# Scores pass: heads and weights turned by VectorE, softmax on a token's own 16 columns, score products in two halves of 32 features

**Profile.** How to read it: one execution, slowest core, us unless ns; L and a number is a source line. 1 busy time by engine, 2 the same in 40 slices (tenths; PEclk the granted TensorE clock), 3 DMA queues, 4 the chain that set the end, 5 groups by cost and what they waited for, 6 DMA issues and landing times. The chain is left out here.

```text
span 7093.6 us, 118134 instructions
## 1 busy us (share of the span) xinstructions
PE 6740.7 (95%) x32880; PEld 5395.7 (76%) x32881; DVE 4252.1 (60%) x5790; ACT 2327.4 (33%) x3591; POOL 1733.7 (24%) x2033
## 2 busy tenths in 40 slices
PE   5799999999999969999988999979999999999998
PEld 2578888878888858887876777757888888888886
DVE  8676666666676746666654433435655655665654
ACT  5232323222232225555552222222322222232322
POOL 0333333333333300000000000003434333343343
PEclk9899999999999979999999999989999999999999
DMA  8888897888988821111112222256666666667664
GB/s 288 191 176 174 168 193 156 179 173 169 193 176 184 177 80 46 49 47 44 50 64 98 106 103 106 106 136 177 178 172 181 168 173 171 176 176 182 179 179 127
DMA packets 589817, 1041.86 MB, mean 147 GB/s; under 512 B 42161, under 2 KB 444081, under 8 KB 577200
## 3 DMA queue, kind: packets, MB, share of 16 engines
q1 hardware_dynamic: 462464, 663.56, 38.2%
q0 software_dynamic: 108864, 344.03, 18.7%
q10 hardware_dynamic: 18432, 33.56, 1.3%
HBM read 756.83 MB, written 306.71 MB: 150 GB/s over the span
## 5 line engine op out<-in xcount | busy, mean ns | idle before, releaser
L744 POOL DMA_INDIRECT m_xg<-normalized_rows,m_x_at x1080 | 1107.2, 1025 | 474.5 <-issue 227.8
L76 PE MATMUL m_ps_g<-m_w_hi,m_x_hi 128*128 128x512 f32 x2112 | 861.3, 408 | 84.8 <-DVE m_x_lo L981 80.4
L76 PE MATMUL m_ps_o<-m_w_hi,m_m_hi 128*128 128x512 f32 x2112 | 841.9, 399 | 16.9 <-DVE m_m_lo L1018 11.5
L78 PE MATMUL m_ps_o<-m_w_hi,m_m_lo 128*128 128x512 f32 x2112 | 841.2, 398 | 0.0
L77 PE MATMUL m_ps_o<-m_w_lo,m_m_hi 128*128 128x512 f32 x2112 | 840.4, 398 | 0.0
L77 PE MATMUL m_ps_g<-m_w_lo,m_x_hi 128*128 128x512 f32 x2112 | 839.6, 398 | 0.0
L78 PE MATMUL m_ps_g<-m_w_hi,m_x_lo 128*128 128x512 f32 x2112 | 838.7, 397 | 0.0
L78 PE MATMUL m_ps_u<-m_w_hi,m_x_lo 128*128 128x512 f32 x2112 | 837.8, 397 | 0.0
L76 PE MATMUL m_ps_u<-m_w_hi,m_x_hi 128*128 128x512 f32 x2112 | 837.5, 397 | 0.0
L77 PE MATMUL m_ps_u<-m_w_lo,m_x_hi 128*128 128x512 f32 x2112 | 837.0, 396 | 0.0
L887 ACT CAST m_w_hi<-m_turned_gate_down 128x1024 fp32r<-128x1024 f32 x512 | 500.0, 1047 | 810.6 <-PE m_ps_o L78 702.8
(11 more groups left out here) (267 smaller groups left out, 12259.3 us busy)
## 6 DMA issues: line engine op xcount, KB each, us to landing
m_nat_gate_down<-n_L_ffn_gate_weight_dram SPq DMA_DIRECT2D x264, 512.0 KB
m_nat_up<-in_L_ffn_up_weight_dram SPq DMA_DIRECT2D x264, 512.0 KB, 13.7
m_nat_gate_down<-n_L_ffn_down_weight_dram SPq DMA_DIRECT2D x128, 512.0 KB, 15.2
turned_down_weights<-m_turned_gate_down SPq DMA_DIRECT2D x32, 2048.0 KB, 17.4
m_turned_gate_down<-turned_down_weights SPq DMA_DIRECT2D x32, 2048.0 KB, 8.7
attention_weights<-s_prob_t ACTq DMA_DIRECT2D x128, 256.0 KB, 2.1
v_prob_t<-attention_weights SPq DMA_DIRECT2D x32, 1024.0 KB, 5.7
m_xg<-normalized_rows,m_x_at POOLq DMA_INDIRECT x1080
```

What stands on the lines that cost most here:

```text
L76: nc.tensor.matmul(out, x_hi, w_hi, start=start, stop=False)
L78: return nc.tensor.matmul(out, x_lo, w_hi, start=False, stop=stop)
L744: nc.gpsimd.indirect_dma_start(xg[:, t.par, b * 256:(b + 1) * 256], None, self.xn.rearrange("n (a h) -> (n a) h", a=4), bass.IndirectOffse ...
```

**Starting point.**

| | before |
|---|---|
| median of 3 runs | 7090.95 us (7087.19 to 7096.11) |
| the profiled execution | 7095.32 us, its span 7093.6 us |
| scores pass, 3250 to 3350 us: PE, DVE, ACT busy | 100%, 67%, 54%, granted clock 1.00 |
| values pass, 3850 to 3950 us: PE, DVE, ACT busy | 98%, 38%, 27%, granted clock 1.00 |
| starts of successive 128x512 matmuls in a slot | 0.23 us apart |

**Computes.**

```python
q = (x @ wq.T).reshape(b, s, H, HD)          # H = 16 heads, HD = 64
k = (x @ wk.T).reshape(b, s, H, HD)
v = (x @ wv.T).reshape(b, s, H, HD)
q = apply_rope(q, inv_freq)
k = apply_rope(k, inv_freq)
scores = jnp.einsum('bshd,bstd->bsht', q, k) / jnp.sqrt(jnp.float32(HD))
weights = jax.nn.softmax(scores, axis=-1)
attn = jnp.einsum('bsht,bstd->bshd', weights, v)
return attn.reshape(b, s, HIDDEN) @ wo.T
```

**Change tried.** Scores pass: q and k are rotated as before and then transposed in 32x32 blocks by VectorE into `by_feature`, so that each quarter of the partitions holds features of 32 of the tile's tokens; a score product is two accumulating matmuls over 32 features each. VectorE multiplies the scores by a 0/1 mask and sums the eight column groups, which leaves a token's 16 columns; the softmax works on 128x256 for the whole tile, and the weights are spread to 128x512, transposed by VectorE and stored by SyncE's queue. TensorE's score slots follow projection slots 7, 8, 10 and 11. Values pass: the 128x512 weights are loaded, and VectorE expands them into the 128x2048 operand.

```diff
-            self.attn = dram("attention_weights", (NT, P, HEADS * P))
+            self.attn = dram("attention_weights", (NT, P, HEADS * Q))
...
+                SLOTS = {7: 0, 8: 1, 10: 2, 11: 3}
+
+                def scores(n, g, first=False):
+
+                        if g == 0:
+                            pe.wait_ge(features_done, n * 2 + 2)
+                        if not (first and g < 2):
+                            pe.wait_ge(masked, n * 4 + (g - 1))
                         for q in range(4):
...
+                            quad = slice(g * Q, (g + 1) * Q)
+                            at = slice(q * P, (q + 1) * P)
+                            for half in range(2):
+                                mm = nc.tensor.matmul(ps_b[g % 2][:, at], by_feature[0][quad, half, at],
+                                                      by_feature[1][quad, half, at], start=half == 0, stop=half == 1)
                         mm.then_inc(sc_done, 1)
...
+                def exp(n):
+                    act.wait_ge(shifted, n + 1)
+                    nc.scalar.activation(compact[:], compact[:], ACT.Exp, scale=HD ** -0.5).then_inc(exp_done, 1)
...
+                def features(n, m, turn):
+
+                    dve.wait_ge(turn, n + 1)
+                    if not (isinstance(n, int) and n == 0):
+                        dve.wait_ge(sc_done, n * 4)
+                    dst = by_feature[m][:]
+                    nc.vector.transpose(dst.rearrange("p two (s h) -> p h two s", h=HEADS),
+                                        qk[m][:].rearrange("p (h two f) -> p h two f", h=HEADS, two=2)
+                                        ).then_inc(features_done, 1)
+
+                def take(n, g):
+
                     dve.wait_ge(sc_done, n * 4 + (g + 1))
...
+                    nc.vector.tensor_tensor(own[:].rearrange("p (q c) -> p q c", q=4),
+                                            ps_b[g % 2][:].rearrange("p (q c) -> p q c", q=4),
+                                            mask[:].unsqueeze(1).to_broadcast([P, 4, P]), ALU.mult).then_inc(masked, 1)
                     dve.wait_ge(masked, n * 4 + (g + 1))
...
+                    nc.vector.tensor_reduce(compact[:, g * 4:g * 4 + 4, :],
+                                            own[:].rearrange("p (q t h) -> p q h t", q=4, h=HEADS), AX.X,
+                                            ALU.add).then_inc(reduced, 1)
+
+                def to_peak(n):
+                    dve.wait_ge(reduced, n * 4 + 4)
+                    nc.vector.tensor_reduce(peak[:], compact[:], AX.X, ALU.max).then_inc(soft, 1)
+                    dve.wait_ge(soft, n * 5 + 1)
+                    nc.vector.tensor_tensor(compact[:], compact[:], peak[:].unsqueeze(2).to_broadcast([P, HEADS, HEADS]),
+                                            ALU.subtract).then_inc(shifted, 1)
+
+                def weights(n):
+                    dve.wait_ge(exp_done, n + 1)
+                    nc.vector.tensor_reduce(total[:], compact[:], AX.X, ALU.add).then_inc(soft, 1)
+                    dve.wait_ge(soft, n * 5 + 2)
+                    nc.vector.reciprocal(total[:], total[:]).then_inc(soft, 1)
+                    dve.wait_ge(soft, n * 5 + 3)
+                    nc.vector.tensor_tensor(compact[:], compact[:], total[:].unsqueeze(2).to_broadcast([P, HEADS, HEADS]),
+                                            ALU.mult).then_inc(soft, 1)
...
+                    nc.vector.tensor_tensor(spread[:], compact[:].unsqueeze(2).to_broadcast([P, HEADS, 2, HEADS]),
+                                            two[:].unsqueeze(1).to_broadcast([P, HEADS, 2, HEADS]), ALU.mult
+                                            ).then_inc(soft, 1)
...
+                    nc.vector.transpose(prob_t[:], spread[:].rearrange("p g t h -> p (g t h)")).then_inc(prob_done, 1)
 
                 def tile(t, first=False, last=False):
-                    x_next = (lambda: None) if last else (lambda: x_parts(t.n + 1, 1 - t.par))
+                    n = t.n - 1
+                    if not first:
+                        rotate(n, 1, k_done, k_turn, isinstance(n, int) and n == 0)
+                        features(n, 1, k_turn)
                     if not last:
                         normalize(At(t.n + 1, t.half + t.par, 1 - t.par))
+                    if not first:
+                        take(n, 0)
+                        take(n, 1)
+                    if not last:
+                        x_parts(t.n + 1, 1 - t.par)
+                    if not first:
+                        take(n, 2)
+                        take(n, 3)
+                        to_peak(n)
                     rotate(t.n, 0, q_done, q_turn, first)
-                    if first:
-                        x_next()
-                    else:
-                        back(t.n - 1, x_next)
-                    rotate(t.n, 1, k_done, k_turn, first)
...
+                    features(t.n, 0, q_turn)
+                    if not first:
+                        weights(n)
...
+                def expand(n):
+                    dve.wait_ge(p_in, n * 16 + 16)
+                    if not (isinstance(n, int) and n == 0):
+                        dve.wait_ge(a_done, n * 2)
+                    for b in range(2):
+                        at = slice(b * 8, b * 8 + 8)
+                        nc.vector.tensor_tensor(prob_t[:, at, :, :].rearrange("p g (a t) h -> p g a (t h)", a=4),
+                                                blocks[:, at, :].unsqueeze(2).to_broadcast([P, 8, 4, Q]),
+                                                quad[:].unsqueeze(1).to_broadcast([P, 8, 4, Q]), ALU.mult
+                                                ).then_inc(p_done, 1)
...
                 def tile(t):
+                    expand(t.n - 1)
                     normalize(t.n + 1)
                     back(t.n - 1)
                     x_parts(t.n + 1, 1 - t.par)
                     residual(t.n - 1)
```

More of the change, by code:

```diff
@@ L52 @@
 PI_IN = 3.1415925
-NEVER = -3.0e38
 class At:
@@ L1130, in scores_pass @@
             turned = sb("turned", [P, BANK])
[L1131 to L1136, removed]
+            by_feature = [sb(f"{m}_by_feature", [P, 2, BANK]) for m in "qk"]
+            own = sb("own", [P, BANK])
+            two = sb("two", [P, 2, HEADS])
+            compact = sb("compact", [P, HEADS, HEADS])
+            peak = sb("peak", [P, HEADS])
             total = sb("total", [P, HEADS])
+            spread = sb("spread", [P, HEADS, 2, HEADS])
+            prob_t = sb("prob_t", [P, HEADS * Q])
             ps_x = self.ps(ctx, "s_ps_x", [P, DB, P])
@@ L1140, in scores_pass @@
             ps_b = [self.ps(ctx, f"s_ps_b{b}", [P, BANK]) for b in range(2)]
[L1141 to L1146, removed]
+            (xt_done, xhi_done, xlo_done, q_done, k_done, q_turn, k_turn, features_done, paired_done, sc_done,
+             masked, reduced, soft, shifted, exp_done, prob_done, pt_stored) = self.sems(
+                ctx, "s", "xt_done", "xhi_done", "xlo_done", "q_done", "k_done", "q_turn", "k_turn", "features_done",
+                "paired_done", "sc_done", "masked", "reduced", "soft", "shifted", "exp_done", "prob_done", "pt_stored")
             x_in = self.sems(ctx, "s", "x_in0", "x_in1")
-            pt_stored = self.sems(ctx, "s", "pt_stored0", "pt_stored1")
             x_tiles = self.x1.rearrange("(i p) h -> i p h", p=P)
             row = lambda a, n: a[n] if isinstance(n, int) else a[bass.ds(n, 1)].rearrange("o p h -> (o p) h")
-            GROUPS = HEADS
-            TB = 8
+            COPIES = 8
             block = ctx.enter_context(nc.Block())
@@ L1161, in load, with store, tile @@
                     sp.dma_start(xt[t.par][:], row(x_tiles, t.n)).then_inc(x_in[t.par], 16)
+                def store(n):
+                    sp.wait_ge(prob_done, n + 1)
+                    sp.dma_start(row(self.attn, n), prob_t[:]).then_inc(pt_stored, 16)
                 load(At.const(0), True)
                 load(At.const(1), True)
-                pairs(sp, 2, NT - 1, load)
-            def t_source(b):
-                return b // 4, b % 4 * 4
+                load(At.const(2))
+                def tile(t):
+                    load(At(t.n + 2, None, t.par))
+                    store(t.n - 1)
+                pairs(sp, 1, NT - 4, tile)
+                tile(At.const(NT - 3))
+                for n in range(NT - 3, NT):
+                    store(n)
+                sp.wait_ge(pt_stored, NT * 16)
             @block.tensor
@@ L1179, in turn_x @@
                     mm.then_inc(xt_done, 1)
[L1181 to L1192, removed]
-                        for q in range(4):
[L1194 to L1207, removed]
-                        mm.then_inc(sc_done, 1)
-                    else:
[L1210 to L1218, removed]
@@ L1235, in tile @@
                             mm.then_inc(k_done, 1)
-                        if not first:
-                            item(t.n - 1, s, isinstance(t.n, int) and t.n == 1)
```

(141 more changed lines are left out.)

**After the run.** Slower: a run takes 0.84% more time than it did.

| | before | after |
|---|---|---|
| median | 7091.79 us (7087.19 to 7100.41, 5 runs) | 7161.15 us (7135.34 to 7164.06, 5 runs) |
| ratio after to before | | 1.0084, 95% interval 1.0063 to 1.0106 |
| profiled execution, its span | 7095.32, 7093.6 us | 7161.15, 7159.4 us |
| first `x_lo` of the scores pass to first `x_lo` of the values pass | 1140.8 us | 1218.5 us |
| first to last `x_lo` of the values pass | 903.8 us | 889.0 us |

The kernel became slower. `x_lo` is the low part of a normalized tile, written once per tile by VectorE in both passes, so its first starts cut the two traces at the same places: the scores pass lost 77.7 us, the values pass gave back 14.8 us, and the rest adds 2.9 us, which makes the net of 65.8 us between the two spans.

A forecast was written before the change was run, and what follows sets the result against it. TensorE bounds the scores pass before the change; after it, a loop through VectorE was to set the tile. 7091 + 48 (scores pass) - 18 (values pass) gave about 7120 us, range 7060 to 7175 us.

The forecast's parts named there:

- TensorE alone gets shorter: Scores pass: dropped transposes save 5.3 us a tile, doubled score products add 4.2; TensorE's tile goes from 33.3 to 32.1 us.
- VectorE has a loop that sets the tile: Scores pass: a once-per-tile loop through VectorE takes 30.7 us plus two transposes, about 34.8 us, and sets the tile.
- taking the last group: Scores pass, VectorE: masking and compacting the scores after a tile's last score slot, 1.4 us.
- peak and shift: Scores pass, VectorE: the softmax's peak and shift after the last scores are compacted, 0.9 us.
- TensorE's part with hand-offs: Scores pass: turning x 0.9 us, slots 8 to 11 with three score groups 5.5 + 6.6, hand-offs 0.3.
- A transpose at a stride of 16 elements: Scores pass, VectorE: each strided transpose may take 1.8 to 2.2 us, where a contiguous 128x1024 one takes 1.21.
- The sum for the scores pass: Scores pass: a tile 1.5 us longer, times 32, makes 48 us more.
- The values pass returns some 18 us: Values pass: weights' load shrinks to a quarter, TensorE's 0.6 us waits go, VectorE's 2.4 us expansion fits; 18 us back.
- The way to the other side: Scores pass: strided writes cost VectorE nothing, 32-row products run shorter; tile 32.1 us, kernel about 7035; chance of faster 0.22.

**Why the prediction held its direction and missed more than half of the size.**

The main cause of the measured outcome: the change closes a loop through VectorE once per tile. VectorE takes a tile's last scores, does the softmax and the two rotations with their transposes, and normalizes the next tile; TensorE needs that normalized tile before it can get to the next last scores. The loop takes 34.66 us where TensorE's own work for a tile takes 32.3 us, and TensorE's wait in the loop also drops its clock in some tiles. The scores pass grew by 77.7 us; with TensorE kept busy through the wait by throwaway transposes it had grown by 36.9 us only. So about 37 us are the loop and about 41 us the clock. The values pass gave back 14.8 us.

Point by point:

- *TensorE alone gets shorter: twelve transposing slots of 0.44 us out, four groups of score products about 1.05 us longer each, 32.1 us per tile.* Right; the terms add up to 32.2. An undisturbed tile of 34.66 us less its two waits of 1.35 and 1.02 us leaves 32.3 us. A group of sixteen score records occupied 1.98 us by starts (forecast about 2.2).
- *VectorE has a loop that sets the tile: 30.7 us plus two transposes, about 34.8 us.* Right, and nearly so in each term: taking the last group 1.80 us (1.4 forecast, the term that was furthest off), peak and shift 0.80 (0.9), rotating q 4.09 (4.0), weights 2.61 (2.5), rotating k and normalizing 8.53 (8.6), TensorE's part with hand-offs 13.2 (13.3). The tile that was followed at the full clock took 34.66 us. That the loop is the cause, and not the doubled products, was tested from both ends: with the two transposes made contiguous (1.97 to 1.25 us each) the kernel took 7088.94 us, 0.15% under the kernel before; with half of one group's products left out, ahead of the wait, it took 7208.42 us, 1.5% over it.
- *A transpose at a stride of 16 elements takes 1.8 to 2.2 us.* Right, 1.97 us; the hint was ScalarE's copies at that stride.
- *The sum for the scores pass: 1.5 us x 32 = 48 us more.* This is the step that failed. It priced the longer tile at the full clock and put the cost of TensorE's waiting at nothing beyond the wait. TensorE, whose stretches in the pass read 100% busy before, now idles 1.35 to 1.6 us per tile for the normalized tile, and in some tiles the granted clock then read 0.50: 128x512 matmuls started 0.43 us apart in place of 0.23, for several microseconds. The Trainium skill, "TensorE: Matmul & The Clock Gate", section "Part 1: The HAM clock gate", says that the engine's activity decides between the two clock levels; the trace agrees, with 0.50 after a wait and 1.00 where the same wait was filled. Mean clocks over 2600 to 3700 us followed the wait: 0.95 with it, 0.99 with it filled, 0.91 with it made about 1 us longer. The term measured 77.7 us, of which some 37 are what the forecast meant and 41 were not in it. The 37 fall short of 48 because the tile before was put too short: counting copies gave 33.3 us, and 20 tiles of the trace give 33.57, so the loop is 1.1 to 1.2 us longer and not 1.5.
- *The values pass returns some 18 us.* Right in direction, 14.8 us in size: the load of the weights went from 1024 KB (5.7 us to landing) to 256 KB (2.9 us), the products no longer waited for it, and VectorE's 2.4 us of expansion fitted before use. This is read from the two traces, and no run changed it alone. The waits that went had been 21.0 us in the whole pass; where the other 6 us went was not shown.
- *The way to the other side: strided writes cost nothing, shorter products.* Neither happened, and the products with 32 rows cost about what those with 64 rows did, 0.25 us each (1.98 us for eight) against 0.27 (1.08 us for four).

The forecast of 7120 us was 29 us over the time before, the measured 7161.15 us is 69 us over it. It lies within the forecast range of 7060 to 7175 us partly by luck: the 41 us of the clock had no place in the sum, and the loop's 11 us too many made up for some of them. The runs after the change spread from 7135 to 7164 us, more than the others, and the mean granted clock of each run goes with its time: 0.976 and 0.975 in the two shortest (7135.34 and 7140.79 us), 0.973 and 0.972 in the three longest (7161.15 to 7164.06 us). With the wait filled, six runs lay within 7 us of each other at 0.978 or 0.979. So the clock's part differs from run to run, and the 41 us are those of the profiled run, the median one. Why the clock falls in some tiles and not in others stays open.

Only a change of order was needed to turn the loss into a gain: with normalizing moved one round earlier, into a stretch where VectorE idled, the kernel took 7074.95 us, 0.37% under the kernel before (0.22% to 0.51%), with all of the changed work in it. TensorE's wait for the normalized tile was gone in that run, and the clock stayed at 1.00.

**What to carry to other kernels.**

When work moves from the bounding engine to one with idle share to spare, don't add up the shares: follow one item once around, through every engine until the same instruction of the next item, and compare that length with the bounding engine's own time. If it is longer, the bounding engine gets a wait it never had. If that engine is TensorE, price the lower clock with the wait, and look for an instruction on the loop that could run a round earlier. Count strided block transposes by a strided row, not by the contiguous one.

**What the runs showed of the hardware that was not expected.**

- Idle gaps of only 1.35 to 1.6 us in a tile of 35 us, on an engine that otherwise idled about 1.0 us of the tile, were enough to bring TensorE to 1.2 GHz in some tiles, and this cost about as much as the longer loop itself (41 us against 37).
- The length of a gap alone does not tell whether the clock falls. With the two transposes made contiguous, four of 13 gaps of 0.34 to 0.38 us ahead of the normalized tile were followed by 0.50. Gaps of 0.9 to 1.1 us ahead of the rotated q stood in every tile of the run that normalizes a round earlier, at a clock of 1.00. What makes the difference was not tested.
- Adding 1.4 us of useless transposes to each tile made the kernel 0.5% faster (1.0036 against 1.0084 of the kernel before), and leaving out about 1 us of products made it 0.7% slower (1.0154).
- VectorE's 128x1024 block transpose took 1.97 us into a stride of 64 bytes, as forecast, and 1.25 us into contiguous elements when only its destination was changed.
